# Reordering a router's normalisation and the low parts around it in a two-block transformer kernel

## What was changed

- GpSimd: the router's power comes ahead of the second `ea` low part, the last sum of bias rows and both `eb` low parts; the three low parts go to VectorE. The powers of LN3 come between the context's low parts instead of behind them, and the order of `weff_sum`, `shift_products` and context parts is another one.
- VectorE: the mean is subtracted from all tiles in one operation while the power is awaited, and one product with the four roots follows (`hn_ready` counts one instead of four).
- ScalarE: takes the copy of the query bias from VectorE; its casts of context parts are placed in other gaps.
- TensorE: one k-step of `main(3)` before the router's transpose, one before the gate product, two before the counts, the bias columns behind the counts; four `fold(0)` products before the first transpose of `tmpw` and two between the transposes; `turn(LN3, 0)` between products of `fold(2)`.
- PSUM banks of the router's transposes, folds, queries, scores, probabilities and last products are renamed to fit.

```diff
@@ -240,7 +240,7 @@
         C_BANK, U_BANK = 4, 7
         LA_BANK = (6, 7)
         HN_BANK, GATE_BANK, COUNT_BANK = 4, 5, 6
-        TMP_BANK = (7, 6)
+        TMP_BANK = (6, 4)
 
         router = bank[GATE_BANK]
         hraw = router[:, 128:128 + NT * HID].rearrange("p (t j) -> p t j", t=NT)
@@ -250,12 +250,12 @@
         allow = router[:, 360:360 + TOP * EXPERTS]
         gden = router[:, 376:376 + NT]
         tg = router[:, 380:380 + NT * TOP].rearrange("p (t k) -> p t k", t=NT)
-        FOLD_BANK = (4, 5, 7, 6)
-        Q_BANK = (4, 5, 7, 2)
-        SCORE_BANK = (4, 6, 0, 1)
-        PT_BANK = (7, 5)
-        AV_BANK = (2, 3, 4, 6)
-        FIN_BANK = (7, 5, 2, 3, 4)
+        FOLD_BANK = (7, 5, 6, 4)
+        Q_BANK = (7, 5, 6, 2)
+        SCORE_BANK = (7, 4, 0, 1)
+        PT_BANK = (6, 5)
+        AV_BANK = (2, 3, 7, 4)
+        FIN_BANK = (6, 5, 2, 3, 7)
 
         pairs = [bank[i][:].bitcast(BF16).rearrange("p (h k t) -> p h k t", h=2, k=KT) for i in AQT_BANK]
         turned = [pairs[t][:, t == NT - 1] for t in range(NT)]
@@ -416,35 +416,36 @@
             for r in range(RT):
                 nc.gpsimd.tensor_scalar(eb[:, r, :], eb[:, r, :], V("coeff")[:, r:r + 1], V("lscale")[:, r:r + 1],
                                         ALU.mult, ALU.mult).then_inc(S["eb_ready"], 1)
-            for r in range(RT):
-                low("ea_hi", r + 1, "ea_lo", ea_l[:, r, :], ea[:, r, :], ea_h[:, r, :])
+            low("ea_hi", 1, "ea_lo", ea_l[:, 0, :], ea[:, 0, :], ea_h[:, 0, :])
             bias_rows(3)
+            inverse_root(4 * NT, NT)
             add_bias_rows(3)
-            low("eb_hi", 1, "eb_lo", eb_l[:, 0, :], eb[:, 0, :], eb_h[:, 0, :])
-            inverse_root(4 * NT, NT)
-            low("eb_hi", 2, "eb_lo", eb_l[:, 1, :], eb[:, 1, :], eb_h[:, 1, :])
             low("lb_hi", 1, "lb_lo", lb_l[:], lb[:], lb_h[:])
             ctx_low(0)
             ctx_low(1)
-            for i in range(KT):
-                cT_low(i)
+            cT_low(0)
+            inverse_root(LN3, 1)
+            cT_low(1)
+            inverse_root(LN3 + 1, 1)
+            cT_low(2)
+            cT_low(3)
             pool.wait_ge(S["u_sb"], 1)
-            inverse_root(LN3, 1)
-            inverse_root(LN3 + 1, 1)
+            shift_products(0)
+            inverse_root(LN3 + TPB, TPB)
+            weff_sum(0)
             cT_low(4)
-            shift_products(0)
-            weff_sum(0)
-            inverse_root(LN3 + TPB, TPB)
+            ctx_low(2)
+            ctx_low(3)
+            weff_sum(1)
             shift_products(1)
             cT_low(5)
             shift_products(2)
-            weff_sum(1)
+            weff_sum(2)
             shift_products(3)
             cT_low(6)
             cT_low(7)
-            weff_sum(2)
             weff_sum(3)
-            for i in range(2, BATCH * CT):
+            for i in range(CT, BATCH * CT):
                 ctx_low(i)
             for m in range(KT):
                 weff_low(m)
@@ -539,6 +540,11 @@
             def weff_high(m):
                 act.wait_ge(S["weff_sum"], m + 1)
                 nc.scalar.copy(weff_h[:, m, :], weff[:, m, :]).then_inc(S["weff_hi"], 1)
+
+            def query_bias():
+
+                act.wait_ge(S["c_done"], 1)
+                nc.scalar.copy(cvec[:], bank[C_BANK][:, 0:KT + 1]).then_inc(S["c_ready"], 1)
 
             def q_evac(b):
                 for m in range(KT):
@@ -599,6 +605,8 @@
             nc.scalar.copy(ea_h[:, 1, :], ea[:, 1, :]).then_inc(S["ea_hi"], 1)
             yT_evac(LN2, 2)
             yT_evac(LN2, 3)
+            add_row_sum(0)
+            add_row_sum(1)
             tmp_evac(0)
             tmp_evac(1)
             for r in range(RT):
@@ -608,27 +616,28 @@
             act.wait_ge(S["d_lb"], 16)
             nc.scalar.copy(lb_h[:], lb[:]).then_inc(S["lb_hi"], 1)
             tmp_evac(3)
-            for t in range(NT):
-                add_row_sum(t)
-            ctx_high(0)
-            ctx_high(1)
+            add_row_sum(2)
             act.wait_ge(S["hnT_done"], 1)
             nc.scalar.activation(hr[:], bank[HN_BANK][:, 0:P], ACT.Relu, bias=V("beta"), scale=V("gamma"))\
                 .then_inc(S["hr_ready"], 1)
+            add_row_sum(3)
             for t in range(NT):
                 act.wait_ge(S["gmax_ready"], t + 1)
                 nc.scalar.activation(gex[:, t:t + 1], gmax[:, t, 0:1], ACT.Exp, bias=gmax[:, t, 1:2], scale=-1.0)\
                     .then_inc(S["gex_ready"], 1)
-            for i in range(KT):
-                cT_high(i)
+            ctx_high(0)
+            query_bias()
+            ctx_high(1)
+            cT_high(0)
 
             for i in range(2):
                 act.wait_ge(S["tmpT_done"], i + 1)
                 nc.scalar.copy(tmpT_h[:, 2 * i:2 * i + 2, :], bank[TMP_BANK[i]][:, 0:2 * P].rearrange("p (t n) -> p t n", t=2))\
                     .then_inc(S["tmpT_hi"], 1)
             fold_evac(0)
-            for i in range(KT, BATCH * KT):
-                cT_high(i)
+            cT_high(1)
+            cT_high(2)
+            cT_high(3)
             rows(LN3, 0)
             fold_evac(1)
             rows(LN3, 1)
@@ -636,18 +645,24 @@
             fold_evac(2)
             yT_evac(LN3, 1)
             fold_evac(3)
+            cT_high(4)
+            ctx_high(2)
             rows(LN3, 2)
             rows(LN3, 3)
+            ctx_high(3)
             yT_evac(LN3, 2)
             yT_evac(LN3, 3)
             act.wait_ge(S["c_ready"], 1)
             q_evac(0)
             shift(0)
+            cT_high(5)
+            cT_high(6)
             shift(1)
+            cT_high(7)
             shift(2)
             shift(3)
             q_evac(1)
-            for i in range(2, BATCH * CT):
+            for i in range(CT, BATCH * CT):
                 ctx_high(i)
             softmax(0)
             weff_high(0)
@@ -748,11 +763,6 @@
             def m_low(m):
                 dve.wait_ge(S["m_hi"], m + 1)
                 tt(m_l[:, m, :], bank[m][:], m_h[:, m, :].bitcast(F32), ALU.subtract).then_inc(S["m_lo"], 1)
-
-            def query_bias():
-
-                dve.wait_ge(S["c_done"], 1)
-                nc.vector.tensor_copy(cvec[:], bank[C_BANK][:, 0:KT + 1]).then_inc(S["c_ready"], 1)
 
             def row_sums():
                 dve.wait_ge(S["aq_ready"], NT)
@@ -855,10 +865,19 @@
             router_in(2)
             router_in(3)
             own.mark(nc.vector.tensor_copy(iota, V("iota")))
+            less_mean = own.mark(tt(hb[:], hraw, hmv[:, :, 0:1].to_broadcast([P, NT, HID]), ALU.subtract))
+
+            def low(hi_sem, n, lo_sem, lo, raw, hi):
+                dve.wait_ge(S[hi_sem], n)
+                tt(lo, raw, hi.bitcast(F32), ALU.subtract).then_inc(S[lo_sem], 1)
+
+            low("ea_hi", 2, "ea_lo", ea_l[:, 1, :], ea[:, 1, :], ea_h[:, 1, :])
             dve.wait_ge(S["rstd_ready"], ROOTS["router"][0])
-            for t in range(NT):
-                ts(hb[:, t, :], hraw[:, t, :], hmv[:, t, 0:1], rstd[:, 4 * NT + t:4 * NT + t + 1], ALU.subtract, ALU.mult)\
-                    .then_inc(S["hn_ready"], 1)
+            own.need(less_mean)
+            tt(hb[:], hb[:], rstd[:, 4 * NT:5 * NT].unsqueeze(2).to_broadcast([P, NT, HID]), ALU.mult)\
+                .then_inc(S["hn_ready"], 1)
+            low("eb_hi", 1, "eb_lo", eb_l[:, 0, :], eb[:, 0, :], eb_h[:, 0, :])
+            low("eb_hi", 2, "eb_lo", eb_l[:, 1, :], eb[:, 1, :], eb_h[:, 1, :])
             dve.wait_ge(S["gate_done"], 1)
             own.then(tt(g[:].rearrange("p t e -> p (t e)"), bank[GATE_BANK][:, 0:NT * EXPERTS], V("gb2"), ALU.add))
             for t in range(NT):
@@ -866,7 +885,6 @@
             for t in range(NT):
                 dve.wait_ge(S["gmax_ready"], t + 1)
                 own.mark(nc.vector.max_index(gidx[:, t, :], gmax[:, t, :], g[:, t, :]))
-            query_bias()
             own.need(own.n)
             tt(oh[:], iota.unsqueeze(1).unsqueeze(1).to_broadcast([P, NT, TOP, EXPERTS]),
                gidx[:, :, 0:TOP].unsqueeze(3).to_broadcast([P, NT, TOP, EXPERTS]), ALU.is_equal).then_inc(S["onehot"], 1)
@@ -1123,7 +1141,9 @@
                 if m == 0:
                     pe.wait_ge(S["ea_lo"], RT)
                     pe.wait_ge(S["eb_lo"], RT)
-                    pe.wait_ge(S["c_ready"], 1)
+                    pe.wait_ge(S["tmp_sb"], NT)
+                if m == 1:
+                    pe.wait_ge(S["tmpw_ready"], NT)
                 for i in steps:
                     r, part = divmod(i, 3)
                     left, right = ((ea_h, eb_h), (ea_h, eb_l), (ea_l, eb_h))[part]
@@ -1135,6 +1155,8 @@
             def turn_experts(i):
 
                 pe.wait_ge(S["tmpw_ready"], 2 * i + 2)
+                if TMP_BANK[i] == C_BANK:
+                    pe.wait_ge(S["c_ready"], 1)
                 for j in range(2):
                     ins = nc.tensor.transpose(bank[TMP_BANK[i]][:, j * P:(j + 1) * P], tmpw[:, 2 * i + j, :], ident[:])
```

(17 more changed lines are left out.)

## What the kernel has to compute

```python
x = x + fake_quant(layernorm(x)) @ fake_quant(ctx)
xf = layernorm(x).reshape(-1, 512)                 # 512 tokens
h = xf @ gw1.T + gb1                               # 32 wide
h = relu((h - mu) * rsqrt(var + 1e-5) * ln_gamma + ln_beta)
gates = h @ gw2.T + gb2                            # 8 experts
top_v, top_i = top_k(gates, 2); top_g = softmax(top_v)
onehot = (top_i[..., None] == arange(8)); counts = onehot.sum(axis=0)
allowed = counts <= capacity
w = einsum('nke,nk,ke->ne', onehot, top_g, allowed)
tmp = einsum('ni,eir->enr', xf, lora_A) * w.T[:, :, None]
x = x + xf @ weight.T + einsum('enr,ero->no', tmp, lora_B) / 16
Q = layernorm(x) @ Wq.T + bq; K = ctx @ Wk.T + bk
x = x + softmax(Q K.T / sqrt(512)) @ ctx
y = layernorm(x)
x = x + y @ W.T + bias + sum_e coeffs_e * scales_e * (y @ A_e.T) @ Bf_e.T
```

## The kernel as it stood

| | us |
|---|---|
| median of 3 executions | 120.73 |
| lowest to highest | 120.49 to 121.49 |
| profiled execution, its own time | 120.75 |
| its span in the profile | 119.0 |

### Its profile

One profiled execution on the slowest core, in us unless ns is written; L12 is line 12 of the kernel. 1 busy time (PEld: TensorE's weight loads), 2 busy tenths in 40 slices (PEclk: granted clock), 3 DMA queues, 4 the chain that ended last, 5 costly groups with the idle time before them and its releaser, 6 DMA issues.

```text
span 119.0 us, 1784 instructions
## 1 busy us (share of the span) xinstructions
PE 108.5 (91%) x607; PEld 89.2 (75%) x609; DVE 71.8 (60%) x216; ACT 65.3 (55%) x124; POOL 78.3 (66%) x79
## 2 busy tenths in 40 slices
PE   5799999999999921999999999999999997999991
PEld 5778875797489801977786999988788885888890
DVE  0279999989499803325599609005815936986431
ACT  4345759897474792460767458229995406244100
POOL 4099377999505999998019700999999995666000
PEclk9999999999999996556999999999999999999999
DMA  2899999997000009300000000000000000000242
GB/s 86 241 315 364 418 412 426 402 411 317 11 0 6 0 3 311 130 0 0 0 0 0 6 0 0 6 0 0 0 0 6 0 0 0 0 0 0 94 176 88
DMA packets 4185, 12.57 MB, mean 106 GB/s; under 512 B 592, under 2 KB 848, under 8 KB 3664
## 3 DMA queue, kind: packets, MB, share of 16 engines
q1 hardware_dynamic: 4176, 12.45, 27.9%
HBM read 11.40 MB, written 1.05 MB: 105 GB/s over the span
## 4 chain that ended last, share of the span: by engine, by line
PE 39%; POOL 30%; DVE 10%; issue 8%; ACT 6%; DMA 4%; SPq 1%; POOLq 0%; DVEq 0%; ACTq 0%
PE bank L1002 7%; PE bank L1004 7%; PE bank L1003 6%; POOL ctx_l L356 6%; DMA wq<-in_wq 4%; POOL weff_l L356 3%; POOL prod L384 3%; PE bank L1079 3%; POOL weff L374 3%; POOL cT_l L356 3%; POOL rstd L332 2%; PE bank L1130 2%; DVE st L706 2%; POOL ea_l L356 2%; POOL cq L351 2%
## 5 line engine op out<-in xcount | busy, mean ns | idle before, releaser
L332 POOL TENSOR_TENSOR rstd<-ve,mhalf 128x1 f32<-128x1 f32 (+2 forms) x12 | 8.8, 737 | 16.3 <-DVE ve L720 15.6
L496 ACT ACTIVATE y<-res,nb,rstd 128x512 f32<-128x512 f32 x8 | 6.4, 816 | 10.7 <-DVE nb L781 10.7
L791 DVE TENSOR_TENSOR yT_l<-bank,yT_h 128x512 fp32r<-128x512 f32 x12 | 8.1, 687 | 6.4 <-ACT yT_h L527 6.3
L356 POOL TENSOR_TENSOR cT_l<-cT,cT_h 128x512 fp32r<-128x512 f32 x8 | 10.1, 1294 | 0.1
L356 POOL TENSOR_TENSOR ctx_l<-ctx,ctx_h 128x512 fp32r<-128x512 f32 x8 | 10.0, 1290 | 0.0
L527 ACT CAST yT_h<-bank 128x512 fp32r<-128x512 f32 x12 | 6.9, 586 | 5.2 <-PE bank L1079 5.2
L384 POOL TENSOR_TENSOR prod<-y,u_bc 128x512 f32<-128x512 f32 x4 | 5.2, 1293 | 6.5 <-ACT prod L552 6.5
L706 DVE BATCH_NORM_STATS2 st<-res 128x6 f32<-128x512 f32 x12 | 8.2, 688 | 0.1
L1002 PE MATMUL bank<-wT_h,yT_h 128*128 128x512 f32 x16 | 8.1, 508 | 0.0
L1160 PE MATMUL bank<-yT_h,m_h 128*128 128x256 f32 x32 | 8.1, 287 | 0.0
L1161 PE MATMUL bank<-yT_h,m_l 128*128 128x256 f32 x32 | 8.0, 282 | 0.0
(11 more groups left out here) (185 smaller groups left out, 343.4 us busy)
## 6 DMA issues: line engine op xcount, KB each, us to landing
ctx<-in_ctx SPq DMA_DIRECT2D x4, 512.0 KB, 9.2
cT<-in_ctxT SPq DMA_DIRECT2D x2, 1024.0 KB, 6.1
wq<-in_wq SPq DMA_DIRECT2D x4, 256.0 KB, 5.6
wk<-in_wk SPq DMA_DIRECT2D x4, 256.0 KB, 5.8
x<-in_x SPq DMA_DIRECT2D x2, 512.0 KB, 7.7
wT<-in_wT SPq DMA_DIRECT2D x1, 1024.0 KB, 12.7
w1T<-in_w1T SPq DMA_DIRECT2D x1, 1024.0 KB, 17.2
out<-res SPq DMA_DIRECT2D x3, 256.0 KB, 2.0
```

Of the source, the lines that this page charges most:

```text
L332: nc.gpsimd.tensor_tensor(rstd[:, i:i + n], ve[:, i:i + n], mhalf[:, 0:n], ALU.pow)\
L356: nc.gpsimd.tensor_tensor(lo, raw, hi.bitcast(F32), ALU.subtract).then_inc(S[lo_sem], 1)
L791: tt(yT_l[:, :, t, :], ln_bank(ln, t)[:].rearrange("p (k t) -> p k t", k=KT), yT_h[:, :, t, :].bitcast(F32), ALU.subtract).then_inc(S["yT_ ...
```

## On the chip

Change in run time: -4.9%.

| | before | after |
|---|---|---|
| median, us | 121.11 | 114.87 |
| lowest to highest | 120.49 to 122.72 | 114.55 to 115.51 |
| profiled execution, its own time | 120.75 | 114.78 |
| its span | 119.0 | 113.0 |
| mean granted clock over the span | 0.957 | 0.985 |

The ratio is 0.9507, 95% interval 0.9435 to 0.958.

A forecast was written before the change was run, and what follows sets the result against it. The router sets the order where the change acts, its own chain then being the longer one. From 120.7 us, less 8.4 and 0.3, plus 0.3 for small new waits, came 112.3 us, between 110.8 and 115.2.

The forecast's parts named there:

- The main cause: Router: TensorE's idle stretch of 4.66 us for the late root, and the half clock behind it, make the gain.
- The rival, that relief of GpSimd made the gain: GpSimd's list, full from 74 to 98 us: moving the root alone would leave the kernel before at 120.7 us.
- The clock falls behind the long wait: Kernel before, after TensorE's idle 4.66 us: granted clock 0.50 to about 56 us, a matmul 0.43 instead of 0.24 us.
- The root starts at 41.6 and ends at 42.6: Router's root on GpSimd: starts at about 41.6 instead of 44.91 and ends near 42.6.
- The one normalising product takes 0.25 us and the transpose comes at 43.0: Router: one product of about 0.25 us gives the transpose its operand near 43.0 instead of 47.0, 4.0 us.
- Three low parts of 0.7 us fit in beside the transpose and the gate: VectorE takes over three low parts of 0.7 us each, two beside the transpose, the Relu and the gate product.
- The clock stays up: TensorE behind the router: no idle stretch; twelve main products take 2.7 instead of 5.2 us, bias columns about half.
- 8.4 us at the first LoRA sum: End of the router's chain: first LoRA product done near 50.1 instead of 58.57, 8.4 us.
- TensorE keeps the lead to the end: Behind the first LoRA product: TensorE, busy without a gap to 99 us, keeps the whole lead if its operands come.
- The late root of the last layer norm is worth 0.3 us: Last layer norm: GpSimd's late root holds back one probability tile; being ahead there gives 0.3 us more.

## Review

### Why the prediction was right in its direction and short of the size

The time forecast was 112.3 us, in a range of 110.8 to 115.2; measured were 114.87. That this lies in the range is in part luck: the lead at the first LoRA sum was put 3.6 us too high, and the end of the kernel gave 1.2 us more than was put down for it.

**The main cause was the forecast one.** In the kernel before, TensorE waited 4.66 us for the router's normalised input because the root stood behind low parts on GpSimd, and it ran at a granted clock of 0.50 for about nine us behind that wait; in the kernel after it waited 1.12 us there and ran at 0.50 for about 3.5. Moving the root alone, in the kernel before, gave 116.91 us against 120.87. Spare matmuls in the wait, with the root as late as ever, kept the clock at 1.00 and gave 117.07. With the root late again in the kernel after, TensorE waited 4.34 us and the kernel took 117.07. The rival, that relief of GpSimd made the gain, falls: putting the three low parts back on GpSimd, with the product read from PSUM, gave 113.22 us, less than the kernel after.

**The clock falls behind the long wait: right.** In the kernel before the granted clock was 0.50 behind the idle stretch of 4.66 us, and 1.00 when that was filled. By the Trainium skill, page "TensorE: Matmul & The Clock Gate", section "What's actually happening", the array's clock is gated to half its 2.4 GHz when TensorE has been idle. These two traces agree.

**The root starts at 41.6 and ends at 42.6: right.** It ran from 41.81 to 42.83.

**The one normalising product takes 0.25 us and the transpose comes at 43.0: wrong.** The product took 1.35 us and the transpose came at 44.27, so this term was 2.7 us and not 4.0. In the kernel before the four small operations, which read PSUM, took 0.30 us each beside GpSimd's `eb` low part. The one product reads two SBUF inputs, started 0.06 us after GpSimd's sum of the bias rows and ended 0.15 us after it. With its first input in PSUM it took 0.29 us beside the same sum. Two SBUF inputs are not slow by themselves: the second `eb` part, four times as wide, took 0.68 us once GpSimd's `lb_l` was done. The Trainium skill, page "SBUF — State Buffer", section "Who interferes with whom", says that a VectorE instruction with two SBUF inputs contends with a GpSimd instruction that reads SBUF, and that one with at most one, outside the modes that use two ports, does not. The pair of 1.35 and 0.29 us agrees with it.

**Three low parts of 0.7 us fit in beside the transpose and the gate: wrong.** The `ea` part did fit, with 0.68 us ahead of the product. But the first `eb` part took 1.78 us beside GpSimd's `lb_l`, and both `eb` parts stand ahead of the gate sum, which started at 46.44, while the gate product began at 45.14 and was forecast to be done near 44.2. With the product reading PSUM and the low parts back on GpSimd, the time from the product to the gate sum fell from 3.58 to 1.67 us. The product reading PSUM did not help alone: the hold moved to the `eb` parts, which then took 1.57 and 1.78 us, and TensorE's wait ahead of the counts grew to 1.74.

**The clock stays up: wrong, and the largest miss.** Two waits were left, 1.12 us ahead of the transpose and 0.86 ahead of the counts, which come from the two steps above. The granted clock was 0.50 from 50.0 to about 53.5 us. Filling both with spare matmuls kept it at 1.00 and gave 113.3 us, so the fall cost 1.6 of the 2.6 us by which the forecast was too low. With the product reading PSUM and the low parts back on GpSimd, three of four executions kept the clock and took 112.73 to 113.38 us; the fourth lost it at 50.0 us behind a single wait of 0.54 us. What part the waits have in the fall, and what part the ten one-column products ahead of it, stays open. The prediction saw the idle stretch as gone, and did not ask what a wait of a quarter of its length would do.

**8.4 us at the first LoRA sum: too much.** It was 4.8 us, 53.75 against 58.59. With both waits filled the sum started at 51.89, which is 6.7 us; so about 1.9 of the missing 3.6 are the clock's, and the other 1.7 lie in the router's later steps.

**TensorE keeps the lead to the end: right. The late root of the last layer norm is worth 0.3 us: too small, it was 1.1.** TensorE is busy in every microsecond from 65 to 99 in both traces. The transposes of the probabilities show its lead: 86.56 against 81.67 us for the first and 96.17 against 91.29 for the last, 4.9 each time. Behind them stands the wait of the last layer norm. First the rows of before, then those of after:

```profile
96.17 0.60 PE L1185 MATMUL bank<-ident,qt 128*128 128x128 f32 x4
...
97.94 0.55 POOL L332 TENSOR_TENSOR rstd<-ve,mhalf 128x1 f32<-128x1 f32 x1
...
98.77 0.82 ACT L496 ACTIVATE y<-res,nb,rstd 128x512 f32<-128x512 f32 x1 [3.88 <-DVE nb L781]
...
99.64 0.66 PE L1079 MATMUL bank<-ident,y 128*128 128x128 f32 x4
...
100.83 0.50 PE L1002 MATMUL bank<-ctx_h,p_h 128*128 128x512 f32 x1 [0.54 <-DVE p_l L922]
...
103.69 0.60 PE L1079 MATMUL bank<-ident,y 128*128 128x128 f32 x4
```
```profile
90.39 0.55 POOL L332 TENSOR_TENSOR rstd<-ve,mhalf 128x1 f32<-128x1 f32 x1 [1.06 <-DVE ve L735]
...
91.29 0.60 PE L1207 MATMUL bank<-ident,qt 128*128 128x128 f32 x4
...
94.50 0.60 PE L1097 MATMUL bank<-ident,y 128*128 128x128 f32 x4
...
97.69 0.60 PE L1097 MATMUL bank<-ident,y 128*128 128x128 f32 x4
```

Before, the root came at 97.94, straight behind GpSimd's `weff` low parts. ScalarE stood 3.88 us for it with the last probability tile behind it in its list, and TensorE waited for that tile. After, GpSimd itself waited 1.06 us for the variance, and TensorE did not wait. The two sets of transposes behind it come 5.1 and 6.0 us earlier than before, so 1.1 us were won here, and 4.9 and 1.1 make the 6.0 of the spans. From the first of these sets to the second it is 4.05 us in all three traces with the old order and 3.2 in all five with the new one. It is 3.2 with the three low parts on GpSimd too, so this gain does not come from the parts that GpSimd gave away but from the rest of the change. Which of the moved calls does it was not tried apart.

**What the rest of the order is worth.** The prediction gave it no size of its own. With the root late, the three low parts on GpSimd and the rest of the change in place the kernel took 117.07 us against 121.16: 4.1 us. Of these, 1.1 are the last layer norm's. The rest is argued from the clock: after the 4.34 us wait the clock was back at full some 3 us later, where in the kernel before it took about nine. Which of the moves in TensorE's list does that, the bias columns behind the counts or the `main` steps ahead, was not tried apart.

### What to carry to other kernels

Price an idle stretch of TensorE by what it does to the clock behind it as well: here 19 useless matmuls in a wait of 4.66 us bought 3.8 us, and filling two waits of about one us each bought another kernel 1.6. Before several small operations on VectorE are merged into one, look where the inputs lie: here a product of two SBUF inputs took as long as the GpSimd operation beside it, and one input left in PSUM removed that. Look also at what stands behind work that is moved to another engine: here two low parts on VectorE stood ahead of the gate sum. With the product reading PSUM, the clock stayed up in one of four executions with them there, and in three of four with them away. And follow a lead to the last wait: a root that GpSimd ran late near the end of the kernel held 1.1 of the 6 us.

### What the runs showed of the hardware

- Short waits can go with a fall of the granted clock. In the kernel after it fell to 0.50 at 50.0 us, behind waits of 1.1 and 0.9 us and ten one-column products, and two microseconds after the second wait had ended; with spare matmuls in both waits it stayed at 1.00. With the product reading PSUM and the low parts back on GpSimd it fell at 50.0 us in one of four executions, behind a wait of 0.54 us.
- The same program kept the clock in one execution and lost it in another: with the product read from PSUM, four executions took 113.03, 114.81, 115.27 and 116.28 us at mean clocks of 1.00, 0.985, 0.985 and 0.967. The time followed the clock.
- The hold between VectorE and GpSimd works both ways: with both `eb` parts drawn out to 1.57 and 1.78 us, GpSimd's `lb_l` beside them took 1.75 us, where it took 1.34 in the kernel after and 1.29 in the kernel before.
